# Attention on one Trainium2 core: half of a score product added by DMA, reciprocals in PSUM, a new order of projections

## The edit

1. Of each group's four products the first (j = 0, `FOLDED`) is halved in the d direction: GpSimd waits for the product to be written, does a multiplication of one column (`fold_mark`), and issues a transfer that adds the upper half of the product to the lower half in SBUF (`accum_op=ALU.add`, 128 x 1024 values). TensorE waits for this transfer, and sums 4 terms of that chunk in place of 8.
2. The reciprocals of the row sums of the three chunks that VectorE handles go to unused columns of the group's PSUM scores, those of the fourth chunk to an SBUF tile of their own: two reciprocals in place of one. The large division reads them from PSUM. TensorE waits for the division of the group before last ahead of chunks 2 and 3.
3. TensorE: the turn of the next batch's tokens is split in its halves with the projection of chunk 0 between them; the four score sums of the second group are together; the projections of chunks 1 and 2 stand before the value sums, 3 and 4 behind them; 5 to 7 stand between the first two and the last two score sums of the next batch's first group.
4. ScalarE: `modulate` and the copies follow that order; the copies of chunks 1 and 2 stand ahead of the second group's exponentials, those of 3 and later behind the square root (`deviation`).

```diff
--- before.py
+++ after.py
@@ -115,7 +115,7 @@
         pv_dve = [sb(f"pv_prod_dve{r}", [P, H, D, H]) for r in range(DVE_PV)]
         top, less = sb("row_max", [P, CU * H]), sb("less_max", [P, CU, HH])
         prob_sb = [sb(f"prob_last{g}", [P, HH]) for g in range(2)]
-        total, recip = sb("row_sum", [P, CU * H]), sb("row_recip", [P, CU * H])
+        total, recip_last = sb("row_sum", [P, CU * H]), sb("row_recip_last", [P, H])
         sums = sb("sums", [P, DVE_PV, E])
         out = [sb(f"out{b}", [P, H, C, D]) for b in range(2)]
 
@@ -128,6 +128,10 @@
         xn_ready, xt_mm, hT_done, shift_a = sem("xn_ready"), sem("xt_mm"), sem("hT_done"), sem("shift_a")
         qkv_mm, qkv_copied = sem("qkv_mm"), sem("qkv_copied")
         qk_prod_ready, qk_summed = sem("qk_prod_ready"), sem("qk_summed")
+
+        FOLDED = (0,)
+        fold_mark = sb("fold_mark", [P, 1])
+        folded = [sem(f"qk_folded{j}") for j in FOLDED]
         top_v, less_v, prob_a, total_v, recip_v = (
             sem("row_max_v"), sem("less_max_v"), sem("prob_a"), sem("row_sum_v"), sem("row_recip_v"))
         pv_prod_ready, pv_summed = sem("pv_prod_ready"), sem("pv_summed")
@@ -135,6 +139,8 @@
         stored = [sem(f"out_stored{b}") for b in range(2)]
 
         score = [ps[:, 2 * g:2 * g + 2, :].rearrange("p a (b s) -> p (a b) s", b=2) for g in range(2)]
+
+        recip = [ps[:, 2 * g + 1, HH:HH + DVE_PV * H] for g in range(2)]
         q_acc = [ps[:, 4 + j, 0:3 * E] for j in range(2)]
         t_acc, o_acc = ps[:, 6, :], ps[:, 7, 0:E]
         x_dram = io["x"].rearrange("n (p c) e -> n p c e", c=C)
@@ -222,6 +228,12 @@
                         qk_prod[c % QK_RING][:, :, :, :],
                         q.unsqueeze(3).to_broadcast([P, D, H, H]), kk.unsqueeze(2).to_broadcast([P, D, H, H]),
                         ALU.mult).then_inc(qk_prod_ready, 1)
+                    if j in FOLDED:
+                        half = qk_prod[c % QK_RING]
+                        pool.wait_ge(qk_prod_ready, k + 1)
+                        nc.gpsimd.tensor_tensor(fold_mark[:, :], ident[:, 0:1], ident[:, 0:1], ALU.mult)
+                        pool.dma_start(half[:, 0:D // 2, :, :], half[:, D // 2:D, :, :],
+                                       accum_op=ALU.add).then_inc(folded[FOLDED.index(j)], 16)
 
             def value_products(t, b, g):
                 v = 2 * t + g
@@ -245,6 +257,7 @@
                     score_products(t + 1, 1 - b, 0)
                 value_products(t, b, 1)
 
+            pool.wait_ge(ident_in, 16)
             score_products(0, 0, 0)
             steps(pool, batch)
 
@@ -278,8 +291,8 @@
                                                 bias=offset[:, c:c + 1], scale=rstd[:, c:c + 1])
                 last.then_inc(xn_ready, 1)
 
-            def modulate(t, b):
-                for r in range(2):
+            def modulate(t, b, rs=range(2)):
+                for r in rs:
                     act.wait_ge(xt_mm, 2 * t + r + 1)
                     act.wait_ge(shift_a, t + 1)
                     need(act, qkv_mm, t * C)
@@ -305,18 +318,18 @@
             def batch(t, b, more=True, far=True):
                 probabilities(t, 0)
                 if more:
-                    modulate(t + 1, 1 - b)
-                    copy_qkv(t + 1, 1 - b, range(2))
+                    modulate(t + 1, 1 - b, range(1))
+                    copy_qkv(t + 1, 1 - b, range(1))
+                    modulate(t + 1, 1 - b, range(1, 2))
+                    copy_qkv(t + 1, 1 - b, range(1, 3))
                 probabilities(t, 1)
-                if more:
-                    copy_qkv(t + 1, 1 - b, range(2, CU + 1))
                 if far:
                     deviation(t + 2)
                     need(act, table_a, t)
 
                     nc.scalar.activation(table[:, :], cT[:, 0:1], ACT.Exp).then_inc(table_a, 1)
                 if more:
-                    copy_qkv(t + 1, 1 - b, range(CU + 1, CU + 2))
+                    copy_qkv(t + 1, 1 - b, range(3, CU + 2))
                 if far:
                     normalise(t + 2, b)
                     shifts(t + 2, b)
@@ -427,7 +440,8 @@
                     reduction(j - 1)
                     if j == 1:
                         dve.wait_ge(total_v, v + 1)
-                        nc.vector.reciprocal(recip[:, :], total[:, :]).then_inc(recip_v, 1)
+                        nc.vector.reciprocal(recip_last[:, :], total[:, DVE_PV * H:CU * H])
+                        nc.vector.reciprocal(recip[g], total[:, 0:DVE_PV * H]).then_inc(recip_v, 1)
                 reduction(DVE_PV - 1)
 
             def divide(t, b, g, full):
@@ -436,12 +450,13 @@
                 need(dve, stored[b], full)
                 dve.wait_ge(pv_sum_v, DVE_PV * v + DVE_PV)
                 dve.wait_ge(recip_v, v + 1)
-                r = recip[:, :].rearrange("p (c q) -> p c q", c=CU).unsqueeze(3).to_broadcast([P, CU, H, D])
+                r = recip[g].rearrange("p (c q) -> p c q", c=DVE_PV).unsqueeze(3).to_broadcast([P, DVE_PV, H, D])
                 o = out[b][:, :, g * CU:g * CU + CU, :].rearrange("p q c d -> p c q d")
                 nc.vector.tensor_tensor(o[:, 0:DVE_PV], sums[:, :, :].rearrange("p c (q d) -> p c q d", q=H),
-                                        r[:, 0:DVE_PV], ALU.mult)
+                                        r, ALU.mult)
                 dve.wait_ge(pv_summed, v + 1)
-                nc.vector.tensor_tensor(o[:, DVE_PV], o_acc.rearrange("p (q d) -> p q d", q=H), r[:, DVE_PV],
+                nc.vector.tensor_tensor(o[:, DVE_PV], o_acc.rearrange("p (q d) -> p q d", q=H),
+                                        recip_last[:, :].unsqueeze(2).to_broadcast([P, H, D]),
                                         ALU.mult).then_inc(norm_v, 1)
 
             def batch(t, b, more=True, far=True, i=None):
@@ -522,8 +537,8 @@
             last.then_inc(mod_mm, 1)
             pe.wait_ge(silu_v, 4)
 
-            def turn(t, b):
-                for r in range(2):
+            def turn(t, b, rs=range(2)):
+                for r in rs:
                     pe.wait_ge(xn_ready, t + 1)
                     need(pe, hT_done, 2 * t + r)
                     for j in range(CU):
@@ -547,10 +562,17 @@
                 need(pe, pv_mult_v, DVE_PV * (v - 1))
                 for j in js:
                     c = g * CU + j
-                    pe.wait_ge(qk_prod_ready, CU * v + j + 1)
-                    for d in range(D):
+                    if j >= 2:
+                        need(pe, norm_v, v - 1)
+                    terms = D
+                    if j in FOLDED:
+                        terms = D // 2
+                        pe.wait_ge(folded[FOLDED.index(j)], 16 * v + 16)
+                    else:
+                        pe.wait_ge(qk_prod_ready, CU * v + j + 1)
+                    for d in range(terms):
                         last = nc.tensor.matmul(score[g][:, j, :], ident[:, :],
-                                                flat(qk_prod[c % QK_RING][:, d, :, :]), start=d == 0, stop=d == D - 1)
+                                                flat(qk_prod[c % QK_RING][:, d, :, :]), start=d == 0, stop=d == terms - 1)
                     last.then_inc(qk_summed, 1)
 
             def sum_values(t, g):
@@ -564,19 +586,18 @@
 
             def batch(t, b, more=True):
                 if more:
-                    turn(t + 1, 1 - b)
-                sum_scores(t, b, 1, range(2))
+                    turn(t + 1, 1 - b, range(1))
+                    project(t + 1, range(1))
+                    turn(t + 1, 1 - b, range(1, 2))
+                sum_scores(t, b, 1, range(CU))
                 if more:
-                    project(t + 1, range(2))
-                sum_scores(t, b, 1, range(2, CU))
+                    project(t + 1, range(1, 3))
                 sum_values(t, 0)
                 if more:
-                    project(t + 1, range(2, CU + 1))
-                    for j in range(CU):
-                        sum_scores(t + 1, 1 - b, 0, range(j, j + 1))
-                        if j != 2:
-                            k = CU + 1 + j - (j > 2)
-                            project(t + 1, range(k, k + 1))
+                    project(t + 1, range(3, CU + 1))
+                    sum_scores(t + 1, 1 - b, 0, range(2))
+                    project(t + 1, range(CU + 1, C))
+                    sum_scores(t + 1, 1 - b, 0, range(2, CU))
                 sum_values(t, 1)
 
             pe.wait_ge(mod_v, 6)
```

## What the kernel has to compute

```python
Q, K, V = proj(Wq, bq), proj(Wk, bk), proj(Wv, bv)      # n, s, e -> n, h, s, d  (h = 16, d = 8)
# n, q, k index as in the kernel: for one token, q and k run over the 16 heads
scores = einsum(Q, K) * scale                           # sum over d
attn = softmax(scores)                                  # over k
out = einsum(attn, V)                                   # sum over k
x = x + ga * (out @ Wo.T + bo)                          # h = layernorm(x) * (1 + ca) + sa went in
x = x + gb * ffn(layernorm(x) * (1 + cb) + sb)          # top 2 of 8 experts and a shared one
```

## Where the time went without the edit

| | |
|---|---|
| median of 3 runs | 890.81 us (890.11 to 890.85) |
| the profiled execution | 890.76 us, span 888.9 us |
| busy over the span | PE 789.5 us (89%), DVE 634.5 (71%), POOL 613.4 (69%), ACT 367.7 (41%) |
| stretch 160 to 200 us (attention) | PE 39.05 us busy of 40, DVE 39.13, POOL 34.10, ACT 10.60; granted clock 1.00 |
| stretch 200 to 240 us (attention) | PE 38.97 us busy of 40, DVE 37.42, POOL 36.37, ACT 11.91; granted clock 1.00 |
| stretch 450 to 700 us (experts) | PE 229.12 us busy of 250, DVE 139.51, POOL 169.41, ACT 130.44; granted clock 0.99 |

### One profiled run, no edit

One profiled execution on the slowest core, in us unless ns is written; L12 is line 12 of the kernel. 1 busy time (PEld: TensorE's weight loads), 2 busy tenths in 40 slices (PEclk: granted clock), 3 DMA queues, 4 the chain that ended last, 5 costly groups with the idle time before them and its releaser, 6 DMA issues.

```text
span 888.9 us, 15664 instructions
## 1 busy us (share of the span) xinstructions
PE 789.5 (89%) x5051; PEld 687.6 (77%) x5051; DVE 634.5 (71%) x1171; ACT 367.7 (41%) x754; POOL 613.4 (69%) x390
## 2 busy tenths in 40 slices
PE   4899999999999999748898797899999999999763
PEld 3688888888888888637595565778999899998661
DVE  5289999999998998958668556224666566667863
ACT  4314141414242311128668243444565565565420
POOL 0979797979797979550274577774677755557881
PEclk9999999999999999869999999999999999999997
DMA  4850101010101031027152111122555545547785
GB/s 165 293 176 0 48 1 48 1 48 1 47 4 44 14 106 24 1 71 244 57 167 71 39 52 46 55 87 66 153 157 158 159 150 159 156 140 219 228 271 182
DMA packets 61163, 91.29 MB, mean 103 GB/s; under 512 B 25904, under 2 KB 36416, under 8 KB 60704
## 3 DMA queue, kind: packets, MB, share of 16 engines
q1 hardware_dynamic: 51584, 70.95, 26.2%
q0 software_dynamic: 8640, 17.84, 5.8%
q10 hardware_dynamic: 864, 1.57, 0.5%
HBM read 64.11 MB, written 35.67 MB: 112 GB/s over the span
## 4 chain that ended last, share of the span: by engine, by line
PE 39%; POOL 6%; ACT 4%; DVE 4%; issue 3%; DMA 1%; ACTq 0%; POOLq 0%; SPq 0%; DVEq 0%
PE ps L972 12%; PE ps L940 6%; PE ps L931 5%; PE ps L961 3%; PE ps L963 3%; PE ps L962 3%; POOL results_scratch L850 3%; ACT feed_space L1052 2%; PE ps L949 1%; PE ps L901 1%; PE ps L920 1%; PE ps L980 1%; PE ps L893 1%; POOL feed_space L859 1%; POOL feed_space L857 1%
## 5 line engine op out<-in xcount | busy, mean ns | idle before, releaser
L221 POOL TENSOR_TENSOR attend_qk_prod<-attend_qkv 128x2048 f32<-128x2048 f32 x64 | 235.5, 3706 | 63.1 <-ACT attend_qkv L295 63.1
L552 PE MATMUL ps<-attend_qk_prod,ident 128*128 128x256 f32 x1024 | 228.7, 381 | 0.0
L552 PEld LDWEIGHTS ps<-attend_qk_prod,ident 128*128 128x128 f32 x1024 | 194.7, 191 | 28.9
L850 POOL DMA_INDIRECT results_scratch<-feed_space,feed_ex x142 | 141.1, 994 | 80.7 <-DVE feed_space L1364 48.7
L836 POOL DMA_INDIRECT slots_scratch<-feed_h_rows,feed_slot x128 | 126.3, 987 | 92.1 <-DVE feed_slot L1269 53.8
L1082 ACT ACTIVATE feed_space<-ps,b 128x256 f32<-128x256 f32 x284 | 111.5, 475 | 123.9 <-PE ps L963 123.8
L421 DVE TENSOR_REDUCE attend_sums<-attend_pv_prod_dve 128x128 f32<-128x2048 f32 x48 | 107.7, 2271 | 0.0
L414 DVE TENSOR_TENSOR attend_pv_prod_dve<-ps,attend_qkv 128x2048 f32<-128x2048 f32 x48 | 107.2, 2259 | 0.0
L961 PE MATMUL ps<-feed_x_split,w_high 128*128 128x256 f32 x284 | 87.2, 307 | 7.5 <-issue 5.9
L972 PE MATMUL ps<-feed_w,feed_space 128*128 128x128 f32 x688 | 85.1, 277 | 5.8 <-issue 5.7
L295 ACT ACTIVATE attend_qkv<-ps 128x384 f32<-128x384 f32 x64 | 31.4, 491 | 133.8 <-PE ps L542 133.8
(11 more groups left out here) (225 smaller groups left out, 1328.3 us busy)
## 6 DMA issues: line engine op xcount, KB each, us to landing
feed_w<-in_w_parts SPq DMA_DIRECT2D x43, 256.0 KB, 3.0
slots_scratch<-in_blank SPq DMA_DIRECT2D x8, 1153.8 KB, 18.5
feed_ex<-slots_scratch SPq DMA_DIRECT2D x71, 130.0 KB
mod_rows<-in_w_parts SPq DMA_DIRECT2D x28, 256.0 KB
attend_x<-in_x SPq DMA_DIRECT2D x8, 512.0 KB, 5.1
o_scratch<-attend_out SPq DMA_DIRECT2D x8, 512.0 KB, 4.1
merged<-in_x SPq DMA_DIRECT2D x8, 512.0 KB, 3.7
merged<-o_scratch SPq DMA_DIRECT2D x8, 512.0 KB, 5.7
```

The costliest lines, as they stand in the source:

```text
L221: nc.gpsimd.tensor_tensor(qk_prod[c % QK_RING][:, :, :, :], q.unsqueeze(3).to_broadcast([P, D, H, H]), kk.unsqueeze(2).to_broadcast([P, D, ...
L552: last = nc.tensor.matmul(score[g][:, j, :], ident[:, :], flat(qk_prod[c % QK_RING][:, d, :, :]), start=d == 0, stop=d == D - 1)
L850: nc.gpsimd.indirect_dma_start(scr["results"], bass.IndirectOffsetOnAxis(ap=to(ex[m % RX])[:, q, :], axis=0), y[b][:, q, :], None).then_in ...
```

## On the chip

Change in run time: -0.5%.

The changed kernel takes 885.72 us (median of 7 runs, 883.99 to 888.62) against 890.11 us before (median of 7, 888.23 to 890.96): the ratio is 0.995, with a 95% interval of 0.9933 to 0.9966. That is faster by 4.4 us, small but clear of the noise. The forecast was 20 us faster, with a range from 862 to 884 us; the direction was right and the size was not.

What follows compares the result with a forecast made beforehand. The prediction took GpSimd to become the limit at 40.3 us per batch, about 40.8 us with gaps; 2.5 us saved over eight batches gives 20 us, less perhaps 1 us at start-up. It forecast 871 us, between 862 and 884.

Steps and rivals of the forecast that it cites:

- the steady loop: Attention's batches: a period of about 40.8 us with gaps, 2.5 us less than before, times eight batches: 20 us.
- the later sum of the first chunk at start-up: At the start of the kernel, summing the first chunk later was put at a cost of perhaps 1 us.
- TensorE's saving: In attention, four of eight terms dropped from two of eight chunks: 3.6 us per batch, leaving TensorE about 39 us.
- VectorE's relief: In attention, shorter waits at the division (2.5 us) and square root (1 us) bring VectorE to about 39.5 us per batch.
- the division's wait: VectorE's division L441 seems to wait for GpSimd's instruction; some 2.5 us once per batch should go with a PSUM operand.
- GpSimd's cost: In attention, two transfers per batch at 1.3 us each on top of 37.7 us: 40.3 us, making GpSimd the limit.
- VectorE's wait for the square root: In attention, this 1.65 us wait should shrink by about 1 us, since the copies no longer stand ahead of it.
- The way to the other side: In attention, adding transfers issue in 4 us or land late: period 45 us, kernel about 903 us; slower had chance 0.10.

## Review

### Why the prediction was right in direction and wrong in size

**The main cause.** The change shortens every batch of attention from 43.4 to 40.5 us, and loses 18.4 us once, before the first row maximum, because the very first adding transfer (the one that adds half of a score product to the other half) is issued into transfer engines that are full. It took 20.2 us from issue to landing where those of the later batches take 4.5 us, and TensorE and then everybody stood for it. TensorE's first score sums start 17.1 us later than before and take 1.3 us longer. At the end of attention, TensorE's last value sum ends at 375.3 us in place of 379.4: 4.0 us of the gain are left, and the whole kernel is 4.4 us shorter. With the first batch alone left without adding transfers the kernel took 867.87 us, 22.7 us less than before (890.58 in the same runs), close to the 20 us that the prediction had put down for the steady loop.

**The step that failed** is one sentence: that the later sum of the first chunk at start-up costs perhaps 1 us. It measured 18.4 us. The prediction gave no working for this 1 us; the only landing that it had was 5.1 us, which the page of the profile gives for the loads of x. That figure is a median of eight, and the start was no median case. The trace of the kernel before had it: its load of x issued at 30.91 us landed after 29.3 us (the answer for that tile from 28 to 60 us, minimum, median, maximum), beside eight transfers of 1,153.8 KB that clear scratch memory and took 18.5 us in the median. That the kernel came out faster at all rests on 4 us that were left over; none of the rivals that the prediction named was about the start.

```profile
DMA to landing us min/median/max: 29.3/29.3/29.3
```

**What the 18.4 us are made of.** With the eight blank transfers spread over the batches, and all adding transfers kept, the first row maximum went from 59.37 to 48.52 us and the kernel to 877.33 us, so 10.9 us are the blanks. The same spreading in the kernel before changed nothing (ratio 1.0003), as nobody waits for a transfer there.

The transfer records of the changed kernel show how. The adding transfer is 128 packets of 4,096 bytes (0.33 us each), eight for each of the 16 transfer engines, and the blanks are packets of 36,920 bytes (1.38 us each). The adding packets, with their completion writes, took 12.9 us from the first to the last, where they take 2.8 us in a later batch. From 33.03 to 36.71 us 48 adding packets and 32 of the blanks start: 48 x 0.33 + 32 x 1.38 = 60 us, about what 16 engines have in 3.68 us. So the two kinds share the engines, three short packets to two long ones. Another 5.6 us lie between the issue and the first packet, and 1.7 us between the last packet and the landing (1.4 and 0.3 us in a later batch); no record shows what they were spent on.

The Trainium skill, page "DMA: Bandwidth & Descriptors", section "Queues, rings and completion order", says that an engine takes its queues in turn and changes only at the border of a packet. The trace agrees that a short transfer waits for long packets of its neighbour. Strictly one for one, the eight packets would have taken 13.7 us (8 x 1.71), and with three to two they take less. The records name no engine, and don't show how a packet of the profile compares with the page's, which typically holds 9 to 17 descriptors.

The other 7.5 us stay even with the blanks out of the way: the transfer still took 9.2 us beside the load of x and the constants, TensorE stood 6.6 us, and the granted clock was at 0.62 from 28 to 32 us and 0.50 (the level of 1.2 GHz) from 32 to 36, so that the halved sums took longer (15.28 us) than the full ones had (13.97 us). At the pace of the full ones they would have taken 12.2 us (56 instructions in place of 64), so by this estimate 3 us are the clock and the rest the transfer; no run takes one of the two away alone.

**TensorE's saving: right in kind, a little high.** The forecast was an eighth of the score sums, 3.6 us per batch. Without any adding transfer, all else kept, the period is 43.60 us, with them 40.53: 3.07 us. Over seven batches that is 21.5 us, and the kernels without any adding transfer and with them from the second batch on differ by 20.6 us (888.48 against 867.87).

**VectorE's relief: the mechanism right, its place in the sum misread.** The division did wait for GpSimd, and with its reciprocals in PSUM it takes 0.55 us every time. But with the new order and without any adding transfer this gave nothing: 888.48 us, ratio 0.9988 (0.9966 to 1.0011), with TensorE busy for 38.90 us of 40 as before (38.97). It is a condition of the gain and no part of it. With the reciprocals put back into SBUF beside the adding transfers, the same division took up to 16.33 us and the kernel 960.43 us. The prediction gave 2.5 us per batch for the division's wait, from a trace in which the wait ended with GpSimd's current product; here it lasted through several, with GpSimd's instructions following each other without a pause. The Trainium skill, page "SBUF — State Buffer", section "Who interferes with whom", says that a VectorE instruction with two SBUF inputs contends with a GpSimd instruction that reads SBUF. Of the ports that the two share it says, in the point on VectorE's two-port modes, that whoever issues first has them for its whole instruction while the other blocks. The traces agree on who contends: 0.55 us with one input in PSUM, 3.09 us and 16.33 us with both in SBUF. They differ in how long: the division stood from 194.31 us, and GpSimd instructions that started at 195.02 us and later still went ahead of it. Nor is the relief whole: another VectorE instruction with two SBUF inputs (128x8) takes 1.44 us once per batch in the changed kernel, and ends as a product of GpSimd ends (209.17 and 209.14 us); before, it took 0.30 us.

**GpSimd's cost: right, a little high.** 1.3 us were put down for GpSimd's part of one adding transfer (a one-column instruction, the wait for the product and the issue); 0.82 us were measured between two products. The period was forecast at 40.8 us and is 40.53. GpSimd isn't the only limit, though: in the stretch from 200 to 240 us VectorE is busy for 39.05 us of 40, GpSimd for 38.80, TensorE for 38.51.

**The new order: not priced by itself.** With the old order of TensorE and ScalarE, and no adding transfer in the first batch either way, the kernel took 876.29 us against 867.87, so it is worth 8.4 us, and what comes back with the old one are VectorE's wait for the square root (1.7 us per batch) and a longer wait of TensorE between its two turns (2.1 us). The prediction counted 1 us per batch of it, for the square root alone.

**The way to the other side that the prediction named**, a transfer that lands so late that TensorE stands before every group, came true for one group alone; the second transfer landed after 10.5 us without anybody standing for it, and in the later batches the landing took 4.5 us.

### What to carry to other kernels

A transfer that is put between two engines has to be priced where it is issued first, not where it is typical: look at the share of the transfer engines in that stretch and at the longest landing there, since a median over a loop hides the start. If the start is full, leave the first round on the old path, which here gave 18 us for a condition on the batch. And before taking a contention out of an engine that doesn't set the period, say what else must change for it to pay. Here it paid nothing without the adding transfers, and with the adding transfers but the reciprocals in SBUF the kernel took 70 us more than before (960.43 against 890.36 us).

### What the runs showed of the hardware

- VectorE's division with both inputs in SBUF took 16.3 us in place of 0.55. It stood through the ends of five GpSimd instructions (they started at 191.39, 195.02, 198.64, 202.27 and 206.29 us), and ended beside the one-column mark at 210.29. They followed an adding transfer's issue without a wait. In the kernel before, where the products followed each other without such an issue, it waited for one (3.09 us). In the long case GpSimd's records overlap by 0.3 us (3 products take 11.21 us, with starts 3.63 us apart), where a row that starts behind a wait shows 10.93 us for 3. Why this makes the difference wasn't tried.
- A 512 KB transfer that adds from SBUF to SBUF costs GpSimd 0.88 us to issue and lands in 4.5 us in the middle of attention (the transfer engines' share there is 0.24), 9.2 us beside a load and small constants, 20.2 us beside 9,230 KB in packets of 36,920 bytes.
- In the changed kernel TensorE is idle for 17.28 us before 44.08 us; its granted clock is at 0.50, the level of 1.2 GHz, for the 12 us ahead of its next work and the first 4 us of it (us busy for PE, PEld, DVE, ACT, POOL; granted clock, DMA share, GB/s):

```profile
32.00:36.00 4.00, 0.00 (x0) 0.00 (x0) 3.94 (x1) 0.03 (x1) 3.91 (x2) 0.50 1.04 385
36.00:40.00 4.00, 0.00 (x0) 0.00 (x0) 0.00 (x0) 3.98 (x10) 0.00 (x0) 0.50 1.04 394
40.00:44.00 4.00, 0.00 (x0) 0.00 (x0) 0.00 (x0) 0.55 (x1) 0.00 (x0) 0.50 1.09 390
44.00:48.00 4.00, 3.92 (x9) 3.20 (x10) 0.00 (x0) 0.00 (x0) 0.00 (x0) 0.50 1.01 342
```
